# Causal attention: 32-row score products with queries copied once, beside full-height maxima products

## The chip, the cores and the metric

One Trainium2 chip, eight cores, one program that runs on all of them with different data. The time is the device time of the slowest core in microseconds. A profile of one execution is read on its slowest core, core 2 of 0 to 7.

## What the reference computes

The model is a "macaron" block on x of shape [1, 2048, 128]: half a feed-forward part, then causal attention, then half a feed-forward part again with the same weights.

```
x = x + 0.5 * ffn(layernorm(x))
x = x + attn(layernorm(x))
x = x + 0.5 * ffn(layernorm(x))

def attn(x):                       # 16 heads of 8 channels, T = 2048
    q, k, v = split(x @ W_attn + b_attn)
    q, k = rope(q), rope(k)
    s = where(causal, q @ k.T / sqrt(8), -inf)
    return (softmax(s) @ v) @ W_proj + b_proj
```

`ffn` is two layers of local-window attention (8 heads of 64 channels) with a gated two-layer network behind it. The change touches `attn` alone.

## The kernel before

Every core holds all 2048 tokens in 16 tiles of 128 for the first feed-forward part and for the keys and values of the causal attention, and owns three of the tiles (384 queries, `QW`). It computes the causal attention and the second feed-forward part for these alone. The three parts are three blocks, one after the other; the second feed-forward part starts from the sums that the attention leaves.

**Heads and slots.** The 16 heads stand in four groups of four (`NG`, `HG`). A head takes a slot of 32 partitions (`SLOT`): its 8 channels are split into high and low parts over 24 rows, and the rows behind them hold the subtracted maximum and the key bias. A group of four heads therefore fills 128 partitions: `kT[:, n, :]` holds the keys of group n, turned, with the four heads above each other.

**Maxima.** `max_unit` (L1581) multiplies 128 queries of one head with up to 512 keys, to find each query's maximum. Its stationary operand is `qmT`, in which the rows of the three other heads are zeroed by a multiplication with `own`, so that all 128 rows can be used. VectorE reduces each result (L1405). A group has 48 such units. Those of group 0 run before the steps; those of groups 1 to 3 are spread over the steps: four in each of steps 0 to 8, three in each of steps 9 to 44, none from step 45. Two PSUM banks are used in turn, so the product of a unit waits until VectorE has reduced the unit two before it.

**Steps.** A step is one group n and one tile kt of 128 keys, 64 steps in all. In a step, TensorE's program order, written out by hand, is: a quarter of the step's maxima, `score_pair(n, kt, 0)`, a quarter, `score_pair(n, kt, 1)`, one turn of another tile if one is due, a quarter, `weigh` of the step before, a quarter. Where a step has three units, the first quarter is empty.

`score_pair` (L1597) computes the scores of two heads, keys by queries, into two PSUM banks; four banks serve two pairs in turn, so a pair waits for the exponential two pairs back (`c_exp`). The products of both heads take the same 128 by 128 keys as stationary operand; the moving operand is `qT`, where each of the four heads has its own copy of the queries with the other heads' rows zeroed. In the last three key tiles of a group (kt 13 to 15, the own tiles; 12 of the 64 steps) a product of the identity with a mask follows each score product into the same bank (L1607), and the products are 384, 256 and 128 queries wide. ScalarE takes the exponential of a pair in one instruction (L1497). `weigh` (L1611) multiplies the values of the four heads (32 columns each, so that four products share the array by columns) with the exponentials, two instructions to a head.

**Queries.** For each group, `turn_queries` (L1573) transposes the queries, with the maxima written into their rows, into the PSUM bank `MISC`, and `out_q` (L1482) on ScalarE copies them to `qT`: four multiplications with `own`, one for each head. Group 0's stand ahead of the steps; those of groups 1 to 3 stand in step kt = 14 of the group before, two behind the exponential of either pair.

The first attention (`score`, L950) has products of another shape: a mask product on the whole array (L962), then products of 64 rows and 64 columns in pairs (L972, L976).

In the profile's rows the shape behind the tile names is rows*columns of the array, then what the operation reads.

Of the kernel before, what the change touches and what calls it, by code (L numbers as in the profile page):

```python
# [16 lines left out]
F32R = mybir.dt.float32r  # L17
BF16 = mybir.dt.bfloat16
ALU = mybir.AluOpType
ACT = mybir.ActivationFunctionType  # L20
# [3 lines left out]
P = 128  # L24
# [29 lines left out]
SLOT = 32  # L54
NG = 4
HG = H2 // NG
QW = OWN * P
# [1121 lines left out]
def lay_out():  # L1179

    maxima, bank = [], []
    done = MAX_BASE[1]
    for s, (n, kt) in enumerate(KEY_STEPS):
        rate = [-(-(MAX_BASE[m + 1] - done) // max(1, KEY_BASE[m] - 3 - s))
                for m in range(1, NG) if MAX_BASE[m + 1] > done]
        new = done + max(rate, default=0)
        job = None
        if n >= 1 and kt == 1:
            job = ("acc", n - 1)
        elif n + 1 < NG and kt == KEY_TILES - 2:  # L1190
            job = ("q", n + 1)
        maxima.append(range(done, new))
        bank.append(job)
        done = new
    return maxima, bank


MAX_AT, MISC_AT = lay_out()
# [13 lines left out]
def causal_block(nc, K, S, dram, after):  # L1212
# [5 lines left out]
    with ExitStack() as stack:  # L1218
        def sb(name, shape, dt=F32):
            return stack.enter_context(nc.sbuf_tensor(f"c_{name}", shape, dt))  # L1220
# [5 lines left out]

        kT = sb("kT", [P, NG, T], F32R)
        qmT = sb("qmT", [P, NG, HG, QW], F32R)
        qT = sb("qT", [P, 2, HG, QW], F32R)
        own = sb("own", [P, HG])  # L1230
        hi = sb("hi", [P, 4, 2 * C], F32R)
        pr = sb("pr", [P, 2, HG, QW])
# [22 lines left out]
        ps = stack.enter_context(nc.psum_tensor("c_ps", [P, 8, 512], F32))  # L1255
        ACC, MISC = 6, 7
# [8 lines left out]
        @block.sync  # L1265
        def _(sp):
            sp.dma_start(watt[:, :], dram["W_attn"]).then_inc(S["c_w"], 16)
            sp.dma_start(wproj[:, :], dram["W_proj"]).then_inc(S["c_in"], 16)
            sp.dma_start(batt[:, :], dram["b_attn"].partition_broadcast(P)).then_inc(S["c_in"], 16)
            sp.dma_start(bproj[:, :], dram["b_proj"].partition_broadcast(P)).then_inc(S["c_in"], 16)  # L1270
            sp.dma_start(cmf[:, :, :], dram["causal_mask"]).then_inc(S["c_in"], 16)
            sp.dma_start(r2c[:, :, :], dram["rope2_c"]).then_inc(S["c_in"], 16)
            sp.dma_start(r2s[:, :, :, :], dram["rope2_s"]).then_inc(S["c_in"], 16)
            sp.dma_start(own[:, :], dram["own"]).then_inc(S["c_in"], 16)
            sp.dma_start(kbias[:, :], dram["key_bias"]).then_inc(S["c_in"], 16)
            after.load_first(sp, S)
# [167 lines left out]
        @block.scalar  # L1444
        def _(act):
            ln_scalar(act, nc, K, S, 2)

            def out_turned(t):
                kind, k, which = TURNS[t]
                act.wait_ge(S["c_tp"], t + 1)  # L1450
                src = ps[:, 6 + t % 2]
                if kind == "y":
                    past(act, S["c_qkv"], t - 1)
                    nc.scalar.copy(yT[t % 2], src).then_inc(S["c_turned"], 1)
                elif kind == "k":
                    nc.scalar.copy(kT[:, which, 512 * GO[k]:512 * (GO[k] + 1)], src).then_inc(S["c_turned"], 1)
                else:
                    for h in range(HG):
                        copied = nc.scalar.activation(qmT[:, which, h], src[:, 0:QW], ACT.Identity, scale=own[:, h:h + 1])
                    copied.then_inc(S["c_turned"], 1)  # L1460

            def high_parts(k):

                four = slice(4 * GO[k], 4 * GO[k] + 4)
                act.wait_ge(S["c_hi"], k + 1)
                high = hi[:, :, :].bitcast(F32)
                for a in range(2):
                    nc.scalar.copy(ks[:, four, :, 2 * D2 * a:2 * D2 * a + D2], slots(high[:, :, C:])
                                   ).then_inc(S["c_ks"], 1)
                if k == 0:  # L1470
                    for a in range(2):
                        nc.scalar.copy(qs[:, :, :, D2 * a:D2 * (a + 1)], slots(high[:, :, 0:C])).then_inc(S["c_qs"], 1)

            out_turned(0)
            out_turned(1)
            act.wait_ge(S["c_zero"], 8)
            for t in range(2, len(TURNS)):
                for k in HIGH_BEFORE.get(t, ()):
                    high_parts(k)
                out_turned(t)  # L1480

            def out_q(n, heads):  # L1482

                past(act, S["c_st"], 2 * KEY_BASE[n - 1] if n else 0)
                act.wait_ge(S["c_q_tp"], n + 1)
                for h in heads:
                    nc.scalar.activation(qT[:, n % 2, h], ps[:, MISC, 0:QW], ACT.Identity,  # L1487
                                         scale=own[:, h:h + 1]).then_inc(S["c_q"], 1)

            def exps(n, kt, pair):  # L1490

                step = KEY_BASE[n] + kt
                off = first_query(kt)
                unit = 2 * step + pair
                act.wait_ge(S["c_st"], unit + 1)
                past(act, S["c_pv"], step - 1)
                nc.scalar.activation(pr[:, step % 2, 2 * pair:2 * pair + 2, off:],  # L1497
                                     ps[:, 2 * (unit % 2):2 * (unit % 2) + 2, off:QW], ACT.Exp,
                                     scale=float(D2) ** -0.5).then_inc(S["c_exp"], 1)

            def out_ot(m):
                act.wait_ge(S["c_ot_tp"], m + 1)
                past(act, S["c_proj"], m)
                nc.scalar.copy(oT[:, 0:QW], ps[:, MISC, 0:QW]).then_inc(S["c_ot"], 1)

            out_q(0, range(HG))
            for s, (n, kt) in enumerate(KEY_STEPS):
                for pair in range(2):
                    exps(n, kt, pair)
                    if MISC_AT[s] and MISC_AT[s][0] == "q":  # L1510
                        out_q(MISC_AT[s][1], (2 * pair, 2 * pair + 1))
            K.bring_table(nc, ACT.Sqrt)
            out_ot(0)

        @block.tensor
        def _(pe):
# [44 lines left out]
            def misc_free(kind, n):  # L1561

                k = MISC_ORDER.index((kind, n))
                if k:
                    before, m = MISC_ORDER[k - 1]
                    if before == "acc":
                        pe.wait_ge(S["c_o"], m + 1)
                    elif before == "ot":
                        pe.wait_ge(S["c_ot"], m + 1)
                    else:  # L1570
                        pe.wait_ge(S["c_q"], HG * (m + 1))

            def turn_queries(n):  # L1573
                misc_free("q", n)
# [22 lines left out]
            def score_pair(n, kt, pair):  # L1597

                unit = 2 * (KEY_BASE[n] + kt) + pair
                off = first_query(kt)  # L1600
                past(pe, S["c_exp"], unit - 1)
                for a in range(2):
                    out = ps[:, 2 * (unit % 2) + a, :]
                    mm = nc.tensor.matmul(out[:, off:QW], kT[:, n, P * kt:P * (kt + 1)], qT[:, n % 2, 2 * pair + a, off:],  # L1604
                                          start=True, stop=True, skip_group_check=True)
                    if kt >= OWN0:
                        mm = nc.tensor.matmul(out[:, off:off + P], K.identb[:, :], cmask[:, 1, :],  # L1607
                                              start=False, stop=True, skip_group_check=True)
                mm.then_inc(S["c_st"], 1)
# [55 lines left out]
            for s, (n, kt) in enumerate(KEY_STEPS):  # L1665
                lots = [MAX_AT[s][len(MAX_AT[s]) * q // 4:len(MAX_AT[s]) * (q + 1) // 4] for q in range(4)]
                for unit in lots[0]:
                    max_unit(unit)
                if kt == 0:
                    pe.wait_ge(S["c_q"], HG * (n + 1))  # L1670
                score_pair(n, kt, 0)
                for unit in lots[1]:
                    max_unit(unit)
                score_pair(n, kt, 1)
                if MISC_AT[s] and MISC_AT[s][0] == "acc":
                    turn_acc(MISC_AT[s][1])
                elif MISC_AT[s]:
                    turn_queries(MISC_AT[s][1])
                for unit in lots[2]:
                    max_unit(unit)  # L1680
                if s >= 1:
                    weigh(*KEY_STEPS[s - 1])
                for unit in lots[3]:
                    max_unit(unit)
# [109 lines left out]
```

## Time and profile before

| | |
|---|---|
| time, median of 3 runs | 873.82 us (873.23 to 875.54) |
| profiled execution, its own time | 877.04 us |
| its span on the slowest core (core 2) | 875.3 us |
| spans of the other cores | 865.6 to 873.1 us |
| TensorE busy | 711.9 us (81%) |
| VectorE busy | 636.6 us (73%) |
| ScalarE busy | 468.5 us (54%) |
| GpSimd busy | 273.2 us (31%) |
| granted TensorE clock, mean of core 2 | 0.901 |

The own time is the span with what lies around it. The busy shares are means over all stages. A granted clock of 1.00 in a stretch is 2.4 GHz, 0.50 is 1.2 GHz.

### The profile page before, as it was taken

The page shows a single profiled execution, that of the slowest core. Times are in us where ns is not written, and L with a number is a line of the kernel's source. Part 1 is how long each engine was busy: PE and PEld are TensorE (multiplying, and loading weights), DVE is VectorE, ACT ScalarE, POOL GpSimd, SP SyncE. Part 2 cuts the span into 40 slices and gives each one's busy share as a digit, 9 for nine tenths or more (in the row PEclk, how much of TensorE's full clock was granted, in tenths as well). Part 3 has the DMA queues.
Part 4 walks back from the last instruction along what each step waited for, and adds up shares of the span by engine and source line. Part 5 has one row for each costly group of instructions (what it writes and reads, how often), then busy time and mean ns, then how long its engine had stood idle before and what let it go on. Part 6 is the DMA issues. An engine that isn't in the chain of part 4 may idle for free. (4 is left out here: it accounts for less than half of the span.)

```text
span 875.3 us, 14701 instructions; the slowest of 8 cores (865.6 to 875.3 us)
## 1 busy us (share of the span) xinstructions
PE 711.9 (81%) x5377; PEld 466.8 (53%) x5377; DVE 636.6 (73%) x1124; ACT 468.5 (54%) x1189; POOL 273.2 (31%) x161
## 2 busy tenths in 40 slices
PE   3787888878999778777889667599999996686685
PEld 1334766667564357656675355355555543364363
DVE  2598999996558979999956779767778502942843
ACT  1546656657537466655664225455666683463453
POOL 0381777763002636777520131000000001340230
PEclk9797999999999969999999877989999996887777
DMA  7102121121000012121110030000000000121110
GB/s 214 42 0 88 49 74 49 50 73 51 13 17 9 1 48 74 49 74 49 50 50 0 17 126 1 1 1 1 1 1 1 1 1 1 58 55 35 39 37 9
DMA packets 27016, 33.04 MB, mean 38 GB/s; under 512 B 8424, under 2 KB 15808, under 8 KB 26688
## 3 DMA queue, kind: packets, MB, share of 16 engines
q1 hardware_dynamic: 26944, 32.09, 13.1%
q8 instruction: 43, 0.70, 0.3%
q14 instruction: 29, 0.24, 0.1%
HBM read 11.96 MB, written 0.20 MB: 14 GB/s over the span
## 5 line engine op out<-in xcount | busy, mean ns | idle before, releaser
L820 ACT ACTIVATE sS<-ps,mx 128x128 f32<-128x128 f32 x304 | 108.8, 386 | 100.3 <-DVE mx L581 100.2
L1405 DVE TENSOR_REDUCE c_mparts<-c_ps 128x1 f32<-128x512 f32 (+2 forms) x192 | 118.7, 654 | 35.8 <-PE c_ps L1589 20.1
L1497 ACT ACTIVATE c_pr<-c_ps 128x768 f32<-128x768 f32 (+2 forms) x128 | 93.4, 770 | 55.9 <-PE c_ps L1604 47.9
L335 POOL TENSOR_TENSOR sS<-sS,rinv 128x512 f32<-128x512 f32 x38 | 58.6, 1541 | 136.7 <-DVE rinv L587 136.7
L920 PE MATMUL ps<-wqkv,sS 128*128 128x512 f32 x152 | 81.1, 665 | 17.4 <-ACT pt L758 7.9
L327 POOL TENSOR_TENSOR qk<-qk,ss 128x1024 f32<-128x1024 f32 x32 | 71.1, 2221 | 75.1 <-DVE ss L534 75.1
L501 DVE TENSOR_TENSOR tb<-qk,rs 128x512 f32<-128x512 f32 x60 | 93.9, 1604 | 0.0
L972 PE MATMUL ps<-qkt 64*64 64x128 f32 x608 | 89.4, 291 | 1.3 <-ACT qkt L766 1.3
L976 PE MATMUL ps<-qkt 64*64 64x128 f32 x608 | 89.5, 291 | 0.0
L513 DVE TENSOR_TENSOR qk<-ta,tb 128x1024 f32<-128x1024 f32 x36 | 87.2, 2422 | 2.9 <-issue 0.5
L440 POOL TENSOR_TENSOR ta<-qk,rc 128x1024 f32<-128x1024 f32 x32 | 83.2, 2601 | 17.6 <-DVE qk L513 15.2
L1589 PE MATMUL c_ps<-c_kT,c_qmT 128*128 128x512 f32 (+2 forms) x192 | 82.4, 459 | 5.1 <-DVE c_vv L1322 3.0
L972 PEld LDWEIGHTS ps<-qkt 64*64 64x64 f32 x608 | 69.6, 142 | 22.0 <-issue 20.1
L988 PE MATMUL ps<-ident,sS 128*128 128x128 f32 x304 | 55.4, 318 | 31.4 <-DVE sS L335 21.0
L1604 PE MATMUL c_ps<-c_qT,c_kT 128*128 128x384 f32 (+2 forms) x256 | 70.3, 360 | 2.6 <-ACT c_qT L1487 1.7
L976 PEld LDWEIGHTS ps<-qkt 64*64 64x64 f32 x608 | 69.6, 142 | 0.0
L581 DVE TENSOR_REDUCE mx<-ps 128x4 f32<-128x512 f32 x76 | 51.5, 681 | 24.4 <-PE ps L976 24.4
L820 ACT ACTIVATION_READ_ACCUMULATOR sS<-ps,mx 128x1 f32 x304 | 68.2, 224 | 0.0
L988 PEld LDWEIGHTS ps<-ident,sS 128*128 128x128 f32 x304 | 38.4, 159 | 46.1 <-DVE sS L335 27.3
L393 POOL MEMSET v<- 128x512 f32 x2 | 1.0, 524 | 195.8 <-POOLq L1218 195.5
L1589 PEld LDWEIGHTS c_ps<-c_kT,c_qmT 128*128 128x128 f32 x192 | 37.4, 198 | 44.0 <-DVE c_mparts L1405 36.9
L920 PEld LDWEIGHTS ps<-wqkv,sS 128*128 128x128 f32 x152 | 30.5, 210 | 55.7 <-issue 51.7
(181 smaller groups left out, 1466.3 us busy)
## 6 DMA issues: line engine op xcount, KB each, us to landing
vs<-v SPq DMA_DIRECT2D x38, 256.0 KB, 2.5
ve<-v SPq DMA_DIRECT2D x76, 128.0 KB, 2.4
wqkv<-in_wqkv SPq DMA_DIRECT2D x4, 768.0 KB, 5.7
w<-in_w SPq DMA_DIRECT2D x4, 341.0 KB
x_tok<-in_x SPq DMA_DIRECT2D x4, 256.0 KB, 7.8
ta<-in_local_mask SPq DMA_DIRECT2D x1, 1024.0 KB, 10.7
rs<-in_rope_s SPq DMA_DIRECT2D x1, 1024.0 KB, 12.8
wo<-in_wo SPq DMA_DIRECT2D x4, 256.0 KB, 4.7
```

The source lines that it names most:

```text
L327: engine.tensor_tensor(qk[:, i].rearrange("p (h d) -> p h d", d=DH), src.rearrange("p (h d) -> p h d", d=DH), ss[:, i].rearrange("p (h o) ...
L440: nc.gpsimd.tensor_tensor(qk_view(ta[:, p]), qk_view(qk[:, i]), rc[:, i].rearrange("p z (o d) -> p z o d", o=1).broadcast_to((P, 2, 16, DH ...
L501: nc.vector.tensor_tensor(tb[:, z * INNER:(z + 1) * INNER].rearrange("p (h a d) -> p h a d", a=2, d=DH // 2)[:, :, ::-1, :], half, sines(i ...
L513: nc.vector.tensor_tensor(qk2[:, i % 2], ta[:, i % 2], tb[:, :], ALU.add).then_inc(S["rot"], 1)
L820: nc.scalar.activation(prob[:, p, s, :], ps[:, 2 + z, j * P:(j + 1) * P], ACT.Exp, bias=mx[:, p, s:s + 1], accum_out=rsum[:, p, s:s + 1]). ...
L920: mm = nc.tensor.matmul(ps[:, qk_bank(i) + z, :], yT[:, P * i:P * (i + 1)], wqkv[:, INNER * z:INNER * (z + 1)], start=True, stop=True)
L972: nc.tensor.matmul(out[0:64, :].rearrange("p (w t) -> p w t", w=2), qt[r:r + DH, p, b, 0:64], windows[:, 1:3] if p else windows[:, 0:4:3], ...
L976: mm = nc.tensor.matmul(out[64:P, :], qt[r:r + DH, p, b, 64:P], kt[r:r + DH, b, p, :], start=False, stop=True, skip_group_check=True)
L988: mm = nc.tensor.transpose(ps[:, 4 + z, j * P:(j + 1) * P], prob[:, p, 4 * (h % 2) + h // 2, :], K.ident[:, :])
L1405: nc.vector.tensor_reduce(mparts[:, n % 2, HG * j + h, part:part + 1], ps[:, max_bank(unit), 0:width], AX_X, ALU.max).then_inc(S["c_max"], 1)
L1497: nc.scalar.activation(pr[:, step % 2, 2 * pair:2 * pair + 2, off:], ps[:, 2 * (unit % 2):2 * (unit % 2) + 2, off:QW], ACT.Exp, scale=floa ...
L1589: mm = nc.tensor.matmul(out[:, 0:width], qmT[:, n, h, P * j:P * (j + 1)], kT[:, n, 512 * part:512 * part + width], start=True, stop=not la ...
```

## The change

The score products now name a head's 32 partitions in both operands, keys and queries. The four heads of a group so use four different bands of 32 rows of the array. The queries need no masking for that, so they are copied to `qT` once for a group and not four times, by one copy that stands behind the exponentials of both pairs of its step. The semaphore `c_q` counts one for a group. The maxima products, with `qmT` and all 128 rows, the mask products and `weigh` stay as they are, and so does the order of all instructions on TensorE.

```diff
-        qT = sb("qT", [P, 2, HG, QW], F32R)
+        qT = sb("qT", [P, 2, QW], F32R)
...
-            def out_q(n, heads):
+            def out_q(n):
 
                 past(act, S["c_st"], 2 * KEY_BASE[n - 1] if n else 0)
                 act.wait_ge(S["c_q_tp"], n + 1)
-                for h in heads:
-                    nc.scalar.activation(qT[:, n % 2, h], ps[:, MISC, 0:QW], ACT.Identity,
-                                         scale=own[:, h:h + 1]).then_inc(S["c_q"], 1)
+                nc.scalar.copy(qT[:, n % 2], ps[:, MISC, 0:QW]).then_inc(S["c_q"], 1)
...
-            out_q(0, range(HG))
+            out_q(0)
             for s, (n, kt) in enumerate(KEY_STEPS):
                 for pair in range(2):
                     exps(n, kt, pair)
-                    if MISC_AT[s] and MISC_AT[s][0] == "q":
-                        out_q(MISC_AT[s][1], (2 * pair, 2 * pair + 1))
+                if MISC_AT[s] and MISC_AT[s][0] == "q":
+                    out_q(MISC_AT[s][1])
...
                     else:
-                        pe.wait_ge(S["c_q"], HG * (m + 1))
+                        pe.wait_ge(S["c_q"], m + 1)
...
                 for a in range(2):
                     out = ps[:, 2 * (unit % 2) + a, :]
-                    mm = nc.tensor.matmul(out[:, off:QW], kT[:, n, P * kt:P * (kt + 1)], qT[:, n % 2, 2 * pair + a, off:],
+                    head = slice(SLOT * (2 * pair + a), SLOT * (2 * pair + a + 1))
+                    mm = nc.tensor.matmul(out[:, off:QW], kT[head, n, P * kt:P * (kt + 1)], qT[head, n % 2, off:],
                                           start=True, stop=True, skip_group_check=True)
...
                 if kt == 0:
-                    pe.wait_ge(S["c_q"], HG * (n + 1))
+                    pe.wait_ge(S["c_q"], n + 1)
                 score_pair(n, kt, 0)
```

## Rows read from the trace of the kernel before

**Rows 1.** Busy time by stretch: us, each engine's busy (instructions), granted clock, DMA

```profile
565.70:576.30 10.60, 7.74 (x29) 5.61 (x33) 3.98 (x12) 6.52 (x9) 0.00 (x0) 0.52 0.00 0
609.70:617.80 8.10, 8.10 (x68) 5.05 (x67) 5.06 (x15) 5.21 (x11) 0.00 (x0) 1.00 0.00 0
...
200.80:303.20 102.40, 93.89 (x543) 56.06 (x543) 71.29 (x163) 56.86 (x113) 25.85 (x15) 1.00 0.08 19
```

**Rows 2.** Timeline of TensorE, one step with three maxima: start, length

```profile
688.65 0.50 PE L1589 MATMUL c_ps<-c_kT,c_qmT 128*128 128x512 f32 x1
688.99 0.51 PE L1604 MATMUL c_ps<-c_qT,c_kT 128*128 128x384 f32 x2
689.34 0.40 PE L1589 MATMUL c_ps<-c_kT,c_qmT 128*128 128x512 f32 x1
689.58 0.51 PE L1604 MATMUL c_ps<-c_qT,c_kT 128*128 128x384 f32 x2
689.93 0.50 PE L1589 MATMUL c_ps<-c_kT,c_qmT 128*128 128x512 f32 x1
690.36 0.85 PE L1621 MATMUL c_ps<-c_pr,c_vv 128*32 128x384 f32 x8
691.14 0.50 PE L1589 MATMUL c_ps<-c_kT,c_qmT 128*128 128x512 f32 x1
```

**Rows 3.** Timeline of VectorE in the same step

```profile
689.19 1.97 DVE L1405 TENSOR_REDUCE c_mparts<-c_ps 128x1 f32<-128x512 f32 x3 [0.52 <-PE c_ps L1589]
```

**Rows 4.** Timeline of the whole array's and the tiled products in the local attention

```profile
121.00 0.27 PE L972 MATMUL ps<-qkt 64*64 64x128 f32 x1
121.01 0.27 PE L976 MATMUL ps<-qkt 64*64 64x128 f32 x1
121.21 0.39 PE L962 MATMUL ps<-mask,identb 128*128 128x512 bf16 x1
```

**Rows 5.** Timeline of TensorE around a one-row product (two windows)

```profile
221.75 0.61 PE L1011 MATMUL ps<-wo,oT 128*128 128x128 f32 x4
...
222.09 0.28 PE L1011 MATMUL ps<-wo,oT 128*128 128x128 f32 x1
222.29 0.22 PE L1110 MATMUL ps<-ident,zn 1*128 1x1 f32 x1
```

**Rows 6.** Timeline of TensorE, a masked step without maxima

```profile
721.33 0.45 PE L1604 MATMUL c_ps<-c_qT,c_kT 128*128 128x384 f32 x1
721.62 0.23 PE L1607 MATMUL c_ps<-c_cmask,identb 128*128 128x128 bf16 x1
721.66 0.42 PE L1604 MATMUL c_ps<-c_qT,c_kT 128*128 128x384 f32 x1
721.92 0.23 PE L1607 MATMUL c_ps<-c_cmask,identb 128*128 128x128 bf16 x1
...
722.53 0.23 PE L1607 MATMUL c_ps<-c_cmask,identb 128*128 128x128 bf16 x1
722.69 0.52 PE L1621 MATMUL c_ps<-c_pr,c_vv 128*32 128x384 f32 x3
```

**Rows 7.** Timeline of TensorE in a step with four maxima

```profile
590.59 0.50 PE L1589 MATMUL c_ps<-c_kT,c_qmT 128*128 128x512 f32 x1 [0.19 <-DVE c_mparts L1405]
...
592.40 0.50 PE L1589 MATMUL c_ps<-c_kT,c_qmT 128*128 128x512 f32 x1
```

**Rows 8.** Timeline of ScalarE and of weight loads, steps without maxima

```profile
709.65 1.51 ACT L1497 ACTIVATE c_pr<-c_ps 128x768 f32<-128x768 f32 x2 [0.36 <-PE c_ps L1604]
711.33 1.51 ACT L1497 ACTIVATE c_pr<-c_ps 128x768 f32<-128x768 f32 x2 [0.17 <-PE c_ps L1604]
713.20 0.81 ACT L1497 ACTIVATE c_pr<-c_ps 128x768 f32<-128x768 f32 x1 [0.36 <-PE c_ps L1604]
...
711.21 0.30 PEld L1604 LDWEIGHTS c_ps<-c_qT,c_kT 128*128 128x128 f32 x2 [0.24 <-ACT c_pr L1497]
```

**Rows 9.** Timeline: the first group's query copies and what follows

```profile
567.67 1.99 ACT L1487 ACTIVATE c_qT<-c_ps,c_own 128x384 fp32r<-128x384 f32 x4 [5.31 <-PE c_ps L1578]
569.71 1.01 PE L1604 MATMUL c_ps<-c_qT,c_kT 128*128 128x384 f32 x2 [1.74 <-ACT c_qT L1487]
```

**Rows 10.** Timeline of TensorE behind the last group's query copies

```profile
696.73 0.33 PE L1604 MATMUL c_ps<-c_qT,c_kT 128*128 128x128 f32 x1 [0.39 <-ACT c_pr L1497]
```

## The prediction

> **What bounds the kernel now.** The page's chain of what ended last reaches back only into the last feed-forward part, so it says nothing of the causal attention. I first cut the 64 steps, from about 566 to 727 us, into stretches and read the busy time of each, then the timeline of TensorE step by step, then that of VectorE and ScalarE beside it. The blocks follow each other, so what these steps gain or lose moves the end of the program by as much.
>
> TensorE is busy for all of the stretch around a group's masked steps, 8.10 of 8.10 us [rows 1]. There no other engine sets the pace.
>
> In a step with three maxima the period is 691.14 - 688.65 = 2.49 us [rows 2]. Two ways are equally long there. The one is TensorE's own order: maximum, pair 0, maximum, pair 1, maximum, `weigh`. The other goes over VectorE: the product at 688.65 gives its result to the reduction at 689.19 [rows 3], and the end of that reduction frees the bank for the product at 689.93, which the pair before it (689.58 and 0.35) reaches at the same moment. VectorE idles 0.52 us in each step, until the product behind `weigh` is there [rows 3]. So TensorE has no slack in these steps: what is added between 688.65 and 689.93 lengthens the step.
>
> In a step with four maxima there is some: the second product waits 0.19 us for VectorE [rows 7]. From it on, TensorE's order sets the time: 592.40 - 590.59 = 1.81 us to the next step's first product.
>
> In the steps without maxima, ScalarE's exponentials and TensorE wait for each other: two steps take 713.20 - 709.65 = 3.55 us, ScalarE idles 0.36 and 0.17 us in them for the score products, and pair 1's weights wait for ScalarE [rows 8].
>
> **What the trace says of products that use a part of the array.** First the gain. Products on different columns of the array run side by side: 976's starts 0.01 us after 972's [rows 4], and `weigh` issues eight in 0.85 us, whose next neighbour starts 0.78 us after the first [rows 2]. Two heads on different rows should do likewise, but the trace has no such pair. The bounds are: the second head starts 0.01 us after the first, as the column tiles do, or 0.175 us after it, as now (a pair takes 689.34 - 688.99 = 0.35 us, [rows 2]). I take the first, as its row is the nearest.
>
> Then the price. Two unpreloaded maxima products of the same width are followed after 0.34 us by a score product (688.65 to 688.99) and after 0.43 us by `weigh` (689.93 to 690.36) [rows 2]: a change of the tile shape costs 0.09 us more. A mask product is followed by a score product after 0.04 us (721.62 to 721.66) and by `weigh` after 0.16 us [rows 6]: 0.12 us more. For rows alone there is one witness: the four products at 221.75 follow each other every 0.11 us ((222.09 - 221.75) / 3), and the one-row product comes 0.20 us behind the last, 0.09 us late [rows 5]. From 64*64 back to the whole array it takes 0.20 us too, behind a product that moves as many columns (121.01 to 121.21, [rows 4]).
>
> A second part of the price: behind a change, weights are not loaded ahead. A score product behind `weigh` takes 0.29 us to the next product (721.33 to 721.62, [rows 6]) where one of a pair takes 0.175: 0.11 us.
>
> The rows of one change of shape after another thus give 0.09 to 0.12 us each, whichever shapes meet; only the pair full height against 32 rows has no row but that of one product [rows 5]. The Trainium skill, page "TensorEngine Tiling (Array Packing)", section "Key Properties", says that a change of the tiling mode, unlike a change of the tile within a mode, drains the engine. The shapes that rows 2, 4 and 6 show agree with it, at about 0.1 us a change. By that rule the sum below holds, 19.6 us; were it not to hold for rows, the sum would be that of the first rival, -4.1 us.
>
> **The change, part by part.** A new pair between two products of full height: 0.29 + 0.09 to the next product, less than 0.01 for the second head, so 0.38 us. Before it, a maxima product takes 0.43 us as ahead of `weigh`.
>
> *Three maxima, 30 steps without masks* (9 to 12, 16 to 28, 32 to 44): 0.43 + 0.38 + 0.43 + 0.38 + 0.43 + 0.78 = 2.83 us against 2.49: +0.34, in all +10.2 us.
>
> *Four maxima, 9 steps:* ahead of the second product a change (0.09) and the pair (0.38 against 0.35) add 0.13 us, inside the 0.19 of waiting. Behind it 0.43 + 0.38 + 0.43 + 0.78 = 2.02 us against 1.81: +0.21, in all +1.9 us.
>
> *Masked steps.* Here score and mask alternate, so each head now changes the shape twice, and no two heads lie side by side. Score to mask becomes 0.38 (against 0.29 for the first, 0.26 for the others), mask to score 0.16 (against 0.04) [rows 6]. Six steps without maxima: 0.09 + 3 x (0.12 + 0.12) = 0.81 each, 4.9 us. Six with three maxima: 0.20 for a first head whose weights were preloaded, 3 x 0.12 for the others, 0.09 + 3 x 0.12 for the ways in, and 0.05 (between 0 and 0.11) for the weights of each of two maxima behind the masks: 1.11 each, 6.7 us. In all +11.6 us.
>
> *Steps 48 to 60, no maxima, no mask:* `weigh` changes the shape on both sides of the pairs already, so nothing is added. The second head leaves the way twice in two steps: 2 x (0.175 - 0.01) of 3.55 us, -0.17 a step, in all -2.2 us. Two exponentials need 2 x (1.51 - 0.81) = 1.40 us of ScalarE [rows 8], so it does not yet stop this.
>
> *The query copies.* Group 0's four run one after another in 1.99 us, while TensorE waits 1.74 us [rows 9]; three of the four go, 3/4 of 1.99 = 1.5 us, and the one that stays ends no sooner than now: -1.4 us. Those of groups 1 and 2 stand where TensorE is always busy [rows 1]: 0; without that cover they would give 1.4 us each. Group 3's hold an exponential up, and with it TensorE by 0.39 us [rows 10]: -0.5 us (0 to -1.4).
>
> Sum: 10.2 + 1.9 + 11.6 - 2.2 - 1.4 - 0.5 = +19.6 us. The profiled execution took 877.04 us, 3.2 us over the median; it would take 896.6, and the median 873.8 + 19.6 = 893.4 us.
>
> **Rivals.**
> *Bands of rows change without cost (faster).* If full height and 32 rows can follow each other like two products of one shape, the added 23.7 us are zero. Steps with three maxima still keep the way over VectorE (0.54 to the reduction, then to 689.93, 0.43 and 0.78 behind it: 2.49), so nothing is gained there; what is left is -2.2 - 1.4 - 0.5 = -4.1 us, 869.7 us. It decides when a change with its weights costs under 0.04 us, a sixth of the 0.20 taken. For it: no row of 32-row products beside full height. Against: rows 4 to 6, and the one-row product above all. The same page, section "Theoretical Speedup", states up to a fourfold gain for a dimension of at most 32. No row here shows that for rows of the array. Chance 0.13.
>
> *The weights are loaded ahead in spite of the change.* Then 0.11 us go from most products behind a change: the steps with maxima come out about even, the masked ones at some +0.4 to +0.5 us, 5 to 6 us in all, against the -4.1: 873 to 876 us. Against it: every product behind `weigh` shows the opposite. Chance 0.07.
>
> *The two heads do not run side by side.* Then each pair in a step with maxima is 0.17 us longer: 30 x 0.34 + 9 x 0.17 = 11.7 us, and the 2.2 us are not gained: 893.4 + 13.9 = 907 us. For it: no row of two row bands. Chance 0.10.
>
> *The clock.* If products of 32 rows let the granted clock fall to 0.5, as it was in the first 10.6 us of the stage (0.52, [rows 1]), TensorE's 2.83 us of a step could double; over the 45 steps with maxima that is up to 127 us, beyond the range. Against: 102 us of the local attention, with the 64-row and 64-column products among others, at 1.00 [rows 1]. Chance 0.03.
>
> **Numbers.** My forecast has 0.67; its own range, 886 to 900 us, holds the change at 0.07 to 0.12 us and the weights at 0.05 to 0.13. With the serial heads above and partly preloaded weights below, the range is 880 to 908 us. About 0.3% is what a measurement of this kernel can tell from no change: slower 0.67 + 0.10 + 0.03 = 0.80, the same 0.07, faster 0.13.
>
> **What would show it.** Right: the period with three maxima near 2.83 us, with four near 3.30, TensorE's gaps on both sides of each pair, two scores 0.01 us apart, VectorE's idle time per step near 0.86 us; a masked step of the last group 0.8 us longer; the steps without maxima near 1.61 us; the first score 1.4 us earlier behind its copy. Wrong: a period of 2.49 us (no cost of a change), scores 0.17 us apart, or a clock under 1.00 between 576 and 727 us.

## Result and profile after

| | before | after |
|---|---|---|
| time, median of 4 runs each | 874.68 us (873.23 to 875.54) | 925.35 us (913.23 to 966.0) |
| ratio, 95% interval | | 1.0443 [1.0413, 1.0473], +38.7 us |
| profiled execution, its own time | 877.04 us | 913.32 us |
| its span on the slowest core | 875.3 us (core 2) | 911.5 us (core 1) |
| granted TensorE clock, mean of that core | 0.901 | 0.862 |

The ratio leaves out two of the four runs after (937.38 and 966.0 us), in which the mean clock of one core was 0.848 and 0.808; with them the loss would be larger. The change is slower, as forecast, but by twice as much: 19.6 us were expected, 38.7 measured. The median lies above the range of 880 to 908 us, and so does the fastest run.

In the changed kernel the maxima products are line 1587, their masks 1591, the scores 1603, the score masks 1606, `weigh` 1620, the exponentials 1495. One step with three maxima of the changed kernel, TensorE's timeline (start, length), against [rows 2]:

```profile
630.11 0.50 PE L1587 MATMUL c_ps<-c_kT,c_qmT 128*128 128x512 f32 x1
630.54 0.44 PE L1603 MATMUL c_ps<-c_qT,c_kT 32*128 32x384 f32 x2
630.92 0.50 PE L1587 MATMUL c_ps<-c_kT,c_qmT 128*128 128x512 f32 x1
631.35 0.44 PE L1603 MATMUL c_ps<-c_qT,c_kT 32*128 32x384 f32 x2
631.72 0.51 PE L1587 MATMUL c_ps<-c_kT,c_qmT 128*128 128x512 f32 x1
632.15 0.85 PE L1620 MATMUL c_ps<-c_pr,c_vv 128*32 128x384 f32 x8
632.94 0.49 PE L1587 MATMUL c_ps<-c_kT,c_qmT 128*128 128x512 f32 x1
```

The period is 632.94 - 630.11 = 2.83 us. Its parts are 0.43, 0.38, 0.43, 0.37, 0.43 and 0.79 us: each change of shape is paid, 0.43 and not 0.34 from a maximum to what follows, and two scores in a pair take 0.44 us together, since the second starts 0.003 to 0.004 us behind the first. On VectorE the three reductions of a step now stretch over 2.30 us, where they took 1.97 [rows 3]; 2.30 - 3 x 0.69 leaves 0.23 us between them. With the 0.52 us ahead of the first (the bracket is the idle time before a row) VectorE idles 0.75 us in a step, where it was 0.52 alone:

```profile
641.93 2.30 DVE L1405 TENSOR_REDUCE c_mparts<-c_ps 128x1 f32<-128x512 f32 x3 [0.52 <-PE c_ps L1587]
```

A masked step with maxima, first of the kernel before, then of the changed one (core 3, at a clock of 1.00):

```profile
611.43 0.38 PE L1589 MATMUL c_ps<-c_kT,c_qmT 128*128 128x256 f32 x1
611.66 0.23 PE L1593 MATMUL c_ps<-c_cmask,identb 128*128 128x128 bf16 x1
611.70 0.36 PE L1604 MATMUL c_ps<-c_qT,c_kT 128*128 128x256 f32 x1
611.90 0.23 PE L1607 MATMUL c_ps<-c_cmask,identb 128*128 128x128 bf16 x1
...
614.41 0.44 PE L1589 MATMUL c_ps<-c_kT,c_qmT 128*128 128x384 f32 x1
```

```profile
617.06 0.38 PE L1587 MATMUL c_ps<-c_kT,c_qmT 128*128 128x256 f32 x1
617.29 0.23 PE L1591 MATMUL c_ps<-c_cmask,identb 128*128 128x128 bf16 x1
617.45 0.38 PE L1603 MATMUL c_ps<-c_qT,c_kT 32*128 32x256 f32 x1
617.76 0.23 PE L1606 MATMUL c_ps<-c_cmask,identb 128*128 128x128 bf16 x1
...
618.23 0.23 PE L1606 MATMUL c_ps<-c_cmask,identb 128*128 128x128 bf16 x1
618.27 0.36 PE L1587 MATMUL c_ps<-c_kT,c_qmT 128*128 128x256 f32 x1
...
620.95 0.44 PE L1587 MATMUL c_ps<-c_kT,c_qmT 128*128 128x384 f32 x1
```

Mask to score went from 0.04 to 0.16 us and score to mask from 0.20 to 0.31: four times each, the step from 2.98 to 3.89 us, +0.91. A maximum behind a mask still follows after 0.04 us (618.23 to 618.27).

At the start of the stage the first pair of scores starts 0.53 us after the start of the one copy, which takes 0.48 us; the four took 1.99 [rows 9]; without maxima, the four exponentials of two steps take 743.37 - 740.17 = 3.20 us from start to start, 1.60 a step, where two steps took 3.55 [rows 8] (the bracket: idle time before):

```profile
563.18 0.48 ACT L1486 CAST c_qT<-c_ps 128x384 fp32r<-128x384 f32 x1 [5.41 <-PE c_ps L1576]
563.71 0.69 PE L1603 MATMUL c_ps<-c_qT,c_kT 32*128 32x384 f32 x2 [0.22 <-ACT c_qT L1486]
```

```profile
740.17 2.92 ACT L1495 ACTIVATE c_pr<-c_ps 128x768 f32<-128x768 f32 x4 [0.28 <-PE c_ps L1603]
743.37 1.51 ACT L1495 ACTIVATE c_pr<-c_ps 128x768 f32<-128x768 f32 x2 [0.28 <-PE c_ps L1603]
```

So far the steps look as forecast. The rest shows only when the stage is cut where the granted clock changes. Before, core 2 (stretch, its length, each engine's busy and instructions: PE, weight loads, VectorE, ScalarE, GpSimd, then granted clock, DMA share, GB/s):

```profile
566.00:576.30 10.30, 7.74 (x29) 5.61 (x33) 3.71 (x11) 6.52 (x9) 0.00 (x0) 0.50 0.00 0
576.30:729.90 153.60, 149.33 (x998) 80.39 (x990) 93.21 (x165) 96.95 (x139) 0.00 (x0) 1.00 0.00 1
```

After, core 1:

```profile
565.00:590.10 25.10, 25.04 (x83) 10.30 (x82) 11.87 (x20) 8.00 (x10) 0.00 (x0) 0.51 0.00 1
590.10:653.60 63.50, 62.80 (x349) 26.60 (x349) 45.07 (x75) 33.08 (x44) 0.00 (x0) 1.00 0.00 1
653.60:664.90 11.30, 11.30 (x52) 4.59 (x52) 7.66 (x16) 5.66 (x7) 0.00 (x0) 0.81 0.01 1
664.90:688.80 23.90, 23.90 (x96) 11.38 (x95) 8.12 (x14) 6.50 (x10) 0.00 (x0) 0.50 0.00 0
688.80:729.80 41.00, 40.57 (x233) 16.48 (x229) 24.89 (x42) 22.48 (x31) 0.00 (x0) 1.00 0.00 1
729.80:740.00 10.20, 10.08 (x53) 3.08 (x53) 0.68 (x3) 6.72 (x10) 0.00 (x0) 0.50 0.01 2
```

After, core 3, whose course those of cores 2 and 4 to 7 resemble up to step 61, but for the length of the start stretch:

```profile
569.40:579.60 10.20, 9.91 (x38) 4.92 (x36) 3.93 (x8) 4.93 (x6) 0.00 (x0) 0.50 0.00 0
579.60:712.70 133.10, 131.75 (x732) 55.96 (x731) 93.62 (x157) 69.37 (x90) 0.00 (x0) 1.00 0.00 1
712.70:729.80 17.10, 16.77 (x86) 6.61 (x85) 1.05 (x3) 8.04 (x13) 0.00 (x0) 0.50 0.00 1
729.80:753.70 23.90, 22.30 (x171) 8.99 (x167) 0.56 (x1) 18.71 (x27) 0.00 (x0) 1.00 0.00 1
```

The kernel before left the level of 0.50 after its first 10 us and did not come back to it in this stage. After, the start stretch at 0.50 lasts 10 to 27 us, depending on the core (7 to 10 before; in both kernels it begins ahead of the first score, so the change lengthens it and does not set it off). On six cores some 17 us more follow from the second masked step of the third group on. Cores 0 and 1 go between 0.81 and 0.50 in the middle, and have 10 us at 0.50 from step 48 on. On five cores the clock falls once more in step 62, for 20 to 24 us that reach past the stage. In the 23.90 us from 664.90 TensorE is busy for 23.90 us by the profile: no wait that it shows accounts for the low level there.

To part the two causes, the stage was cut at the starts of ScalarE's first exponential of each step, for every core. "Full clock" is the lowest of the eight cores for each step, summed over the steps (the first two steps are at 0.50 on all cores). A masked step's first scores fall into the step ahead of it in this cut.

| stretch | forecast | full clock, after - before | core 1 after - core 2 before |
|---|---|---|---|
| first query copies | -1.4 us | 1.79 - 3.30 = -1.5 | -1.5 |
| four maxima, 9 steps | +1.9 | 30.6 - 27.0 = +3.6 | 37.8 - 28.5 = +9.3 |
| three maxima, 30 steps | +10.2 | 87.1 - 76.3 = +10.8 | 91.6 - 76.5 = +15.1 |
| masked, with maxima, 6 steps | +6.7 | 20.7 - 16.3 = +4.4 | 27.2 - 16.3 = +10.9 |
| masked 45 to 47, with the last copies | +1.9 | 7.4 - 6.4 = +1.0 | 7.4 - 6.4 = +1.0 |
| steps 48 to 60 | -2.2 | 22.3 - 23.5 = -1.2 | 24.9 - 23.5 = +1.4 |
| masked 61 to 63 | +2.4 | 6.8 - 4.8 = +2.0 | 8.9 - 4.8 = +4.1 |
| sum | +19.6 | 176.7 - 157.4 = +19.3 | 199.6 - 159.3 = +40.3 |

Between the two executions, the slowest core's stage is 40.3 us longer and its span 36.2 us; 4 us are made up outside this stage. About half of the stage's loss is work at full clock, with a sum close to the forecast, and half is the clock. Over the eight cores the changed kernel's stage takes 182.7 to 199.6 us, 6.0 to 22.9 us above its full-clock sum; the kernel before lay 0.6 to 2.8 us above its own.

### The profile page after: what moved, and what is told of

Its sections match the earlier page's. It is cut to its first block and busy times, and to the rows that moved or that the text cites. A ratio compares the mean times of both kernels' runs of the same rounds, so it can differ in the third digit from the quotient of the medians.

```text
span 911.5 us, 14687 instructions; the slowest of 8 cores (896.4 to 911.5 us)
## 1 busy us (share of the span) xinstructions
PE 758.5 (83%) x5377; PEld 468.3 (51%) x5377; DVE 640.0 (70%) x1124; ACT 466.8 (51%) x1177; POOL 273.2 (30%) x161
## 5 line engine op out<-in xcount | busy, mean ns | idle before, releaser
L1405 DVE TENSOR_REDUCE c_mparts<-c_ps 128x1 f32<-128x512 f32 (+2 forms) x192 | 122.0, 656 | 67.6 <-PE c_ps L1591 31.7
L1495 ACT ACTIVATE c_pr<-c_ps 128x768 f32<-128x768 f32 (+2 forms) x128 | 96.6, 771 | 99.3 <-PE c_ps L1603 69.3
L1587 PE MATMUL c_ps<-c_kT,c_qmT 128*128 128x512 f32 (+2 forms) x192 | 96.3, 533 | 4.6 <-DVE c_vv L1322 3.0
L972 PEld LDWEIGHTS ps<-qkt 64*64 64x64 f32 x608 | 69.5, 141 | 21.4 <-issue 19.6
L1587 PEld LDWEIGHTS c_ps<-c_kT,c_qmT 128*128 128x128 f32 x192 | 41.5, 221 | 58.1 <-issue 34.6
L1603 PE MATMUL c_ps<-c_qT,c_kT 32*128 32x384 f32 (+2 forms) x256 | 69.3, 482 | 1.6 <-ACT c_pr L1495 1.4
L581 DVE TENSOR_REDUCE mx<-ps 128x4 f32<-128x512 f32 x76 | 51.5, 681 | 19.3 <-PE ps L976 19.3
L1620 PE MATMUL c_ps<-c_pr,c_vv 128*32 128x384 f32 (+2 forms) x512 | 61.3, 558 | 0.0
```

Of the source, the lines that this page charges most:

```text
L972: nc.tensor.matmul(out[0:64, :].rearrange("p (w t) -> p w t", w=2), qt[r:r + DH, p, b, 0:64], windows[:, 1:3] if p else windows[:, 0:4:3], ...
L1405: nc.vector.tensor_reduce(mparts[:, n % 2, HG * j + h, part:part + 1], ps[:, max_bank(unit), 0:width], AX_X, ALU.max).then_inc(S["c_max"], 1)
L1587: mm = nc.tensor.matmul(out[:, 0:width], qmT[:, n, h, P * j:P * (j + 1)], kT[:, n, 512 * part:512 * part + width], start=True, stop=not la ...
```

## Experiments

Two theories of the low stretches were put against each other, and each expectation names the sign by which either would show. **G, the gaps:** the changes of shape and the weight loads behind them leave holes between TensorE's products, and these bring the clock down. **R, the rows:** it is the products of 32 rows, in place of full-height ones, that go with the low clock, and the gaps do not matter.

**gaps_full.** The kernel before, with a 32-row product of four columns ahead of each pair in steps with maxima, and ahead of each score in masked steps. The scores stay at full height, so TensorE has the changes without the 32-row scores.

```
+ if kt >= OWN0 or (a == 0 and len(MAX_AT[KEY_BASE[n] + kt])):
+     head = slice(SLOT * (2 * pair + a), SLOT * (2 * pair + a + 1))
+     nc.tensor.matmul(out[:, off:off + 4], kT[head, n, P * kt:P * (kt + 1)],
+                      qT[head, n % 2, 2 * pair + a, off:off + 4], ...)
```

> The kernel before, with full-height scores, plus a product of 32 rows and 4 columns ahead of a score pair in steps with maxima and ahead of each score in masked steps, so that it changes the tile shape as often as the changed kernel does, and leaves out nothing. Shape cost: a step with three maxima goes from 2.49 to 3.1 to 3.4 us, in all 895 to 915 us with the clock at 1.00. Theory G (the clock fell because the changes leave TensorE idle): the granted clock falls to 0.5 as in the changed kernel, for 17 us or more at the start of the steps and for 17 us around steps 45 to 48. Theory R (the clock fell because products of 32 rows count for less): the clock is as in the kernel before, 1.00 from about 10 us behind the first score to the last step, on all cores.

Measured: 919.15 us (917.85 to 920.91), ratio 1.0468 [1.0411, 1.0525], above the 895 to 915 us expected. TensorE (core 0) and that core's windows:

```profile
643.34 0.50 PE L1589 MATMUL c_ps<-c_kT,c_qmT 128*128 128x512 f32 x1
643.77 0.27 PE L1606 MATMUL c_ps<-c_qT,c_kT 32*128 32x4 f32 x1
643.96 0.62 PE L1609 MATMUL c_ps<-c_qT,c_kT 128*128 128x384 f32 x2
644.42 0.39 PE L1589 MATMUL c_ps<-c_kT,c_qmT 128*128 128x512 f32 x1
```

```profile
561.70:575.30 13.60, 11.58 (x40) 7.63 (x40) 3.69 (x9) 6.52 (x9) 0.00 (x0) 0.50 0.00 0
575.30:763.10 187.80, 186.64 (x1107) 103.13 (x1106) 95.82 (x163) 100.99 (x138) 0.00 (x0) 1.00 0.00 1
```

Way in (0.43 us) and way out (0.19) are paid as in the changed kernel, on top of full-height scores, so the step with three maxima takes 3.15 us. Yet the clock stays close to that of the kernel before: 1.00 from the start stretch to the end of the steps on seven of eight cores, with one fall of 10.2 us on the eighth. The start stretch is 10 to 13.7 us, on one core 23.9, where it was 7 to 10. Nearly all of the +41 us is work: the full-clock sum is 197.6 us, 40.2 over the kernel before. The changes of shape alone, G, thus do not bring the falls of the changed kernel; they may lengthen the start stretch.

**all_bands.** The changed kernel, with the maxima in 32-row bands too, their queries copied once and unmasked. All products of queries and keys then have one shape; if R holds, the clock gets worse though most changes are gone.

```
- nc.tensor.matmul(out[:, 0:width], qmT[:, n, h, P*j:P*(j+1)], kT[:, n, 512*part:512*part + width], ...
+ head = slice(SLOT * h, SLOT * (h + 1))
+ nc.tensor.matmul(out[:, 0:width], qmT[head, n, P*j:P*(j+1)], kT[head, n, 512*part:512*part + width], ...
```

> The changed kernel with the maxima products in bands of 32 rows too, and their queries copied once. Shape cost: no change of shape is left between maxima and scores; a step with three maxima is back at 2.45 to 2.55 us (the way over VectorE and weigh), the masked steps stay dear. Theory G: the clock is 1.00 in the unmasked steps; 870 to 885 us. Theory R: with no full-height product but masks, the clock is below 1.00 for much of the stage, a step with three maxima over 3 us, over 925 us.

Measured: 964.2 us (960.84 to 966.05), ratio 1.0975 [1.0912, 1.1039]. Windows of core 1:

```profile
570.70:789.10 218.40, 201.25 (x841) 72.89 (x841) 97.94 (x175) 78.18 (x107) 0.00 (x0) 0.50 0.00 1
789.20:809.60 20.40, 19.59 (x147) 7.37 (x143) 0.00 (x0) 17.11 (x24) 0.00 (x0) 1.00 0.01 2
```

The whole of the steps with maxima and the masked steps behind them run at 0.50, on all cores; a step with three maxima takes 3.74 us. This is the sign named for R; G's, 870 to 885 us at 1.00, did not come. Two things limit it. In a step with three maxima TensorE waits 0.46 us for VectorE, so a lack of work is a rival that this run does not rule out. And from step 50 (52 on one core) to step 61 the clock stands at 1.00 on all cores, the second row above, although up to step 60 TensorE has nothing but the same 32-row scores and `weigh`. In step 62, the second masked one, all eight fall again, for 23.9 us.

**masks_behind.** The changed kernel, with both scores of a pair ahead of both masks: half of the shape changes of a masked pair, and its two heads side by side.

```
-                if kt >= OWN0:
+            if kt >= OWN0:
+                for a in range(2):
+                    out = ps[:, 2 * (unit % 2) + a, :]
...
```

> The changed kernel with both scores of a pair ahead of both masks, so a pair in a masked step changes the shape twice, not four times. Shape cost: the three masked steps of a group go from 10.99 back to 8.7 to 9.3 us, 6 to 9 us less in all. Theory G: the fall of the clock around steps 45 to 48 goes too, another 3 to 5 us, so 895 to 905 us; theory R: that fall stays.

Measured: 889.71 us (888.51 to 933.21), ratio 1.0118 [1.0033, 1.0203]: some 28 of the 38.7 us come back, more than either theory forecast. TensorE, core 5:

```profile
706.77 0.44 PE L1603 MATMUL c_ps<-c_qT,c_kT 32*128 32x384 f32 x2
707.14 0.29 PE L1608 MATMUL c_ps<-c_cmask,identb 128*128 128x128 bf16 x2
707.36 0.44 PE L1603 MATMUL c_ps<-c_qT,c_kT 32*128 32x384 f32 x2
```

A masked pair takes 0.59 us where two masked heads took 2 x (0.37 + 0.16) = 1.06. Steps 45 to 47 take 5.4 us, less than in the kernel before (6.4). The 17 us fall behind step 45 shrinks to 3.4 us on most cores (6.8 on one); the start stretch stays at 17 to 27 us. At full clock the masked steps take 8.0 us less by the cut of the table (20.7 to 16.7, 7.4 to 5.4, 6.8 to 4.8), inside the 6 to 9 expected; the rest of the 28 goes with the clock. The order also shortens the fall to a fifth, and no core falls in step 62. The 32-row scores are the same, so R's sign, a fall that stays, did not come; this is nearer to G's, a fall that goes.

**last_group.** The kernel before, with 32-row scores, one query copy and the masks behind both scores in the last group alone, whose steps 48 to 63 have no maxima between them.

```
+ if n == NG - 1:
+     if heads[0]:
+         nc.scalar.copy(qT[:, n % 2, 0], ps[:, MISC, 0:QW]).then_inc(S["c_q"], 1)
+     return
...
+ head = slice(SLOT * (2 * pair + a), SLOT * (2 * pair + a + 1))
+ mm = nc.tensor.matmul(out[:, off:QW], kT[head, n, P * kt:P * (kt + 1)], qT[head, n % 2, 0, off:], ...)
```

> The kernel before, with 32-row scores and one query copy in the last group of heads alone, where no maxima stand between the pairs, and its masks behind both scores. Shape cost: 13 steps at 1.61 instead of 1.78, three masked steps some 0.15 us less each, the copies 0.5 us: 3 us less than before, 870 to 872 us. If 32 rows alone pull the clock down (theory R), it falls in the last group and the kernel is slower than before by 5 us or more.

Measured: 873.36 us (868.83 to 876.5), ratio 0.9953 [0.9924, 0.9981], faster than both kernels: a gain of 0.5% over the one before, 4.1 us (0.0047 x 877.64), small but with 1 outside its interval. Steps 48 to 60 take 21.3 us on five of eight cores against 23.5: -2.2 us. On three cores a fall of 3.4 to 6.8 us at about 697.6 takes 1 to 2 us of that. Steps 45 to 47, in which the single copy replaces four and nothing else differs, take 5.46 us against 6.43: -1.0 us. The sign named for R, a kernel slower by 5 us or more, did not come. On the five cores without a fall 32-row scores stand between one `weigh` and the next at 1.00 throughout.

**full_masks_behind** takes the order of the masks alone (the diff of masks_behind, on the kernel before), at full height, in all groups, to see how much of this is the order.

> The kernel before, full height everywhere, with both scores of a pair ahead of both masks in the masked steps. If the saving of that order in the changed kernel came from the changes of shape alone, nothing moves here: 2.02 us for step 61 stays within 0.1 us and the time within 0.3%. If it also frees the weight loads (0.26 against 0.175 us behind a mask), a masked step is 0.2 to 0.3 us shorter, 2 to 4 us in all.

Measured: 873.71 us (869.69 to 878.21), ratio 0.9996 [0.9975, 1.0017]. In the trace three masked steps together take 0.2 to 0.3 us less; the time doesn't show it. The clock is at 1.00 behind the start stretch on all cores, as in the kernel before: with full-height scores the order of the masks does not matter to it. **last_group_masks_behind** joins the two diffs.

> The kernel before with 32-row scores and one query copy in the last group alone, and both scores ahead of both masks in all groups. Steps 48 to 60 at 1.60 us as in last_group; if the order of the masks gives something at full height, 1 to 3 us less than last_group: 867 to 870 us, ratio 0.990 to 0.995.

Measured: 871.48 us (870.39 to 907.33), ratio 0.9965 [0.9946, 0.9984], inside the interval of last_group alone and short of the 867 to 870 us expected. The order of the masks in the other groups adds nothing that can be told, so the gain is that of last_group's own edits, of which the trace shows the scores and the copy.

**change_again.** The changed kernel unaltered (no edit), to see whether the falls belong to one execution.

> The changed kernel once more, unaltered, for the comparison on one chip with the runs beside it. If the stretches of lower clock come from the kernel and not from that one execution, the start of the steps and steps 45 to 48 show 0.5 again on all cores, for 10 to 27 and 17 us; ratio to before 1.03 to 1.06.

Measured: 938.42 us (908.54 to 970.31), with no ratio. The falls return on all eight cores, the start at 10 to 27 us and the one behind step 45 at 17 to 20.5 us; five cores fall again in step 62. Core 3:

```profile
562.90:583.40 20.50, 20.44 (x69) 8.81 (x69) 8.66 (x16) 7.57 (x9) 0.00 (x0) 0.50 0.00 0
583.40:709.60 126.20, 125.16 (x696) 53.17 (x696) 88.50 (x150) 66.11 (x86) 0.00 (x0) 1.00 0.00 1
709.60:726.60 17.00, 16.67 (x86) 6.67 (x86) 1.05 (x3) 7.79 (x14) 0.00 (x0) 0.50 0.01 1
```

No core has a stretch at 0.81 followed by 0.50 here: that part, on cores 0 and 1 of one execution, is not a steady cost of the change.

**maxima_twice** is the changed kernel with the full-height maxima of steps 0 to 8 issued twice, to see whether more full-height work at the start lifts the clock sooner.

```
+ for again in range(2 if n == 1 and part != 2 else 1):
      mm = nc.tensor.matmul(out[:, 0:width], qmT[:, n, h, ...], kT[:, n, ...], ...)
```

> The changed kernel with each full-height maxima product of steps 0 to 8 issued twice into its bank (36 products more, the output the same). If 32-row products lower the clock because they use little of the array (theory R), the full-height products added bring it up sooner: the low stretch at the start of the steps is 7 to 14 us on most cores, as before, where the changed kernel shows 10 to 27 us. If a 32-row product keeps the clock down whatever stands beside it, the stretch stays at 17 us or more. At full clock a step with four maxima grows from 3.30 to 3.9 to 4.2 us.

Measured: 916.15 us, one run. The start stretch is 10.2 us on one core, 13.7 on five and 20.5 on two; over the 16 cores of the two profiles of the changed kernel its median was 20.5. It points the way R says, with an overlap. The doubled work costs what it gives back: a step takes 4.00 us, against 3.30. The fall behind step 45 is absent on five cores (steps 45 to 47 in 7.44 us), although nothing was changed there; these five fall in step 61 instead, for 23.9 us. Two cores have a fall of 23.9 us at about 617 us, which no core of the changed kernel's profiles has there. So one execution cannot place single falls.

**filler.** The changed kernel, with three full-height products of 512 keys whose results nobody reads in each masked step without maxima (45 to 47 and 61 to 63).

```
+ if kt >= OWN0 and not len(MAX_AT[s]):
+     pe.wait_ge(S["c_max"], MAX_BASE[NG])
+     for f in range(3):
+         nc.tensor.matmul(ps[:, 4 + f % 2, :], qmT[:, n, f, 0:P], kT[:, n, 512*f:512*(f+1)], ...)
```

> The changed kernel with three full-height products of 512 keys more in each masked step without maxima (steps 45 to 47 and 61 to 63), behind the masks and ahead of weigh, where the array is at full height already, so no change of shape is added; nobody reads them. Theory R (32-row products use little of the array, and that lowers the clock): the fall to 0.5 around steps 45 to 50, 17 us in all cores of the changed kernel that were not low before, goes or shrinks to under 7 us, and steps 45 to 47 take 8.6 to 9.6 us where they took 10.7, although they do more. If the alternation of shapes lowers it whatever else is done, the fall stays at 17 us and the steps take 12 to 14 us.

Measured: 909.12 us, one run without a ratio. The fall behind step 45 shrinks from 17 to 3.4 us on six of eight cores (none on one, 6.8 on another). On two cores the clock falls in step 61 in spite of the added products, for 10.2 and 13.7 us. Core 1:

```profile
717.70:721.10 3.40, 3.40 (x24) 0.80 (x16) 0.35 (x2) 1.77 (x3) 0.00 (x0) 0.50 0.00 0
721.10:751.80 30.70, 27.07 (x197) 11.66 (x195) 1.47 (x4) 20.18 (x29) 0.00 (x0) 1.00 0.00 1
```

Steps 45 to 47 take 9.64 us with nine more products in them, against 10.7 us without at the lower clock. Adding work made these steps shorter. Over steps 45 to 63 it is even (9.64 + 23.05 + 8.9 = 41.6 us, core 3 of the changed kernel 10.75 + 23.95 + 6.76 = 41.5): evidence on the cause, not a remedy. Added products of 32 rows were not tried in their place, so it is not shown that their height is what counts.

**maxima_bands.** The kernel before, with only the maxima in 32-row bands (the diff of all_bands, on the kernel before); the scores keep all rows.

> The other half: the kernel before, with the maxima products in bands of 32 rows and their queries copied once, the scores at full height with their four copies. It changes shape about as often as the changed kernel in the steps with maxima, and not in masked ones except at maxima. Shape cost: a step with three maxima 2.8 to 3.0 us. Theory R: the full-height scores are two thirds of the columns, so the clock is about as in the changed kernel or better; 0.5 at the start of the steps for 10 to 30 us, then 1.00; 885 to 910 us. If the maxima at 32 rows are what took the clock away in all_bands, it is at 0.5 for over 100 us here too and the time is over 930 us.

Measured: 1006.86 us, one run; core 4:

```profile
562.30:821.60 259.30, 255.79 (x772) 104.14 (x772) 100.30 (x172) 79.00 (x105) 0.00 (x0) 0.50 0.00 0
```

A level of 0.50 for 259 us on all cores, and 5.48 us for a step with three maxima. The branch by which the clock would do about as well as in the changed kernel missed; the one with over 100 us at 0.50 and a time over 930 us came. With full-height scores left between them, banded maxima are worse than banded scores. R had expected the first branch, since two thirds of the columns are at full height here. The low level ends at step 45 or 46 on all cores, with the last maxima.

**Taken together**, neither theory holds as it was put. For the masked steps without maxima four runs make a square. With full-height scores there is no fall in either order (the kernel before, full_masks_behind). With 32-row scores it is some 17 us where scores and masks alternate (changed kernel, all eight cores of change_again) and 3.4 us on most cores where two scores stand ahead of two masks (masks_behind). So the 32-row scores are needed for this fall, and the order changes its length. That 32-row products by themselves bring the low level is not shown: between one `weigh` and the next they ran at 1.00 in last_group and all_bands.

## Why the prediction was wrong

**What held.** The price of a change of shape: 2.83 us forecast and 2.83 measured for a step with three maxima, 3.30 and 3.30 with four, 1.61 and 1.60 without. The second head starts 0.003 to 0.004 us behind the first, not 0.175, so the rival of serial heads is out; so are the two by which a change costs nothing or the weights are loaded ahead. The Trainium skill, page "TensorEngine Tiling (Array Packing)", section "Key Properties", lets a change of the tiling mode drain the engine; the pair of shapes for which the rows of before had one weak witness, 128 rows against 32, agrees, with 0.43 us in place of 0.34 behind a maximum. For the two heads, the Trainium skill, page "TensorE: Matmul & The Clock Gate", Part 3, has products on different row bands start about 4 ns apart; the trace agrees, with 3 to 4 ns. The sum of work at full clock came to +19.3 us against +19.6, partly by luck, as the errors of the terms below cancelled.

**Terms that were mis-sized.** A masked step with maxima was put at +1.11 us; it costs +0.91. Its first score pays 0.11 us, not the 0.20 charged to a preloaded one, and the two maxima behind masks pay nothing (0.04 us), not 0.05 each. Masked 45 to 47 gave +1.0 against +1.9, and 61 to 63 +2.0 against +2.4. In the first of these the query copies, put at -0.5, gave -1.0 (last_group). VectorE's idle time per step, put at 0.86 us, is 0.75. The nine steps with four maxima came to +3.6 against +1.9: the period at 1.00 is as forecast, and the rest is in the steps at 0.50 at the start. Steps 48 to 60 gave -1.2, not -2.2, because each core spends some of them at 0.50; in last_group, on cores without a fall, they give -2.2. The three maxima came to +10.8 against +10.2.

**The step that failed** is the rival "The clock", with its chance of 0.03, and with it the assumption that the stage stays at 1.00 from 576 to 727 us. Its direction was written down (32-row products could let the granted clock fall), but it was dismissed on one witness, the local attention at 1.00 [rows 1]. That witness was misread. Of the 543 products in those 102 us only 64 are of 64 rows, all of them before 212 us; the other 91 us at 1.00 hold none. The 79 us ahead, with 273 such products among 764, stood at 0.94:

```profile
121.00:200.00 79.00, 64.79 (x764) 51.16 (x761) 77.20 (x91) 46.49 (x181) 53.86 (x26) 0.94 0.22 61
212.00:303.20 91.20, 82.69 (x380) 46.69 (x379) 64.63 (x131) 49.88 (x85) 23.11 (x13) 1.00 0.05 11
```

TensorE also had more idle time there, so this does not speak for the rival either; and no row of it has 32-row products. The low level was in the same group of rows, 10.6 us at 0.52, and no part of the forecast asked what would make it longer. On core 1 the stage lies 22.9 us over its full-clock sum, 21.0 more than on core 2 before; that is the missing half. gaps_full shows that the changes of shape alone do not do it. full_masks_behind and masks_behind, beside the two kernels, show that in the masked steps the 32-row scores are needed and that their alternation with masks makes the fall long. In all_bands and maxima_bands the level stays at 0.50 at least as long as 32-row maxima run, and filler shortens a fall with added products, which are of full height.

**What stays open.** What in a mix of shapes lets the clock fall: 32-row scores between one `weigh` and the next ran at 1.00, 32-row maxima between full-height scores at 0.50. What decides how long a fall lasts: maxima_twice and change_again show it to differ by 10 us and more between cores that run the same program. masks_behind shortens the fall with the same scores; whether by the shorter masked steps or by the fewer changes of shape was not tried by itself. What set off the stretches at 0.81 and the falls in step 62 was not tried either.

## What to carry to other kernels

Price a change of the array's shape from rows in which two shapes meet (here 0.09 to 0.12 us, and as much again for weights that are not loaded ahead), and group the products of a shape before splitting them. Then read the granted clock stage by stage, over all cores, and check that a stretch taken as a witness holds the products that it is to speak for. Take a product of fewer rows among full-height ones as a risk to the clock that can cost as much as the change itself. Here narrow bands paid only where no full-height product of another kind had to stand between them: in the last group alone they gave 0.9953 [0.9924, 0.9981].

## What the runs showed of the hardware

TensorE's granted clock stood at 0.50 (1.2 GHz) for 218 us of all_bands and 259 us of maxima_bands, with the engine busy 201 of 218 and 256 of 259 us: a busy engine by the profile does not mean the higher level. Nor do 32-row products mean the lower one: in last_group, on core 0, they ran at 1.00 for the 23.90 us from 701.0 us on, most of it with `weigh` alone between them. Adding nine full-height products to three steps made those steps 1.1 us shorter. On core 1 a third level, 0.81, stood for 11.3 us in one execution, and on core 0 of the same die for 1.9 to 3.4 us at a time. Two 32-row products on different bands started 3 to 4 ns apart.
